# A fused spectral transformer layer on one core: eight reorderings, and the transform table's second low half on GpSimd

## What was changed

It changes the order of work, or the engine, in these places:

- ScalarE's conversion of the gate and up scales goes from within the head to the head's end.
- The second low half of the transform table is made by GpSimd; each half has a semaphore of its own.
- In the last tile of stage A the first low hidden half goes ahead of two spectral steps, and a weight fold goes behind the pair's last step.
- In the last tile of stage B all steps of the spectral product are VectorE's (`vector_spectrum`), and the decoding and splitting of the down weights are spread over the blocks 4 to 13 in another way.
- In the first tile of stage C one product goes from GpSimd to VectorE, and one wait of ScalarE's is for the decoded values and not for the split ones.
- At the end of each FFN tile the second transposed high half goes ahead of the last SiLU.
- At the end ScalarE's copy of block 2 goes ahead of the square of block 3, the first square has one wait less, GpSimd makes only the shift of the norm (128x1), and ScalarE makes the norm of blocks 0 to 2 by Identity with that shift as its bias.

```diff
@@ -159,7 +159,7 @@
 
 
 Z_SHARED = [n for n in Z_STEPS if n[:-1] in ("z_rr", "z_ii", "z_ri", "z_ir", "z_i", "zu_i")]
-POOL_C = {1: Z_SHARED[:2], 2: Z_SHARED[2:5], 3: Z_SHARED[5:6], 5: Z_SHARED[6:9], 6: Z_SHARED[9:]}
+POOL_C = {1: Z_SHARED[1:2], 2: Z_SHARED[2:5], 3: Z_SHARED[5:6], 5: Z_SHARED[6:9], 6: Z_SHARED[9:]}
 BETWEEN = (2, 5, 6)
 Z_MADE = ("zfix0", "zur1")
 IFFT_AFTER = {8: [0], 9: [1, 2], 10: [3]}
@@ -167,10 +167,15 @@
 ACT_C_LATE = {4: ["zhi0"], 7: ["zhi1"]}
 DVE_C_EARLY = {j + 1: [f"{n}{s}" for s in IFFT_AFTER[j] for n in ("y_lo", "y_hi", "stat", "aggr")] for j in IFFT_AFTER}
 DVE_C_EARLY[NI] = [n for n in DVE_C_EARLY[NI] if n not in ("stat3", "aggr3")]
-DVE_C_LATE = {2: ["zr0"], 3: ["zur0", "zfix0"], 5: ["zlo0"], 6: ["zr1", "zur1"], 7: ["zlo1"]}
+DVE_C_LATE = {1: ["zrr0"], 2: ["zr0"], 3: ["zur0", "zfix0"], 5: ["zlo0"], 6: ["zr1", "zur1"], 7: ["zlo1"]}
 DVE_C_END = ["stat3", "aggr3"]
 
-GU_CONVERT, DN_DECODE, DN_SPLIT = 3, 4, 5
+Z_VECTOR = [f"{z}{p}" for p in range(2) for z in ("z_rr", "z_ii", "z_ri", "z_ir", "z_i", "z_r", "zu_i", "zu_r", "fix_i")
+            if z != "fix_i" or p == 0]
+Z_VECTOR_AT = {1: Z_VECTOR[:4], 2: Z_VECTOR[4:9], 4: Z_VECTOR[9:13], 5: Z_VECTOR[13:15], 6: Z_VECTOR[15:]}
+GU_CONVERT = 3
+DN_DECODE = {4: [0], 5: [1], 6: [2], 7: [3], 8: [4], 9: [5, 6], 10: [7], 11: [8], 12: [9], 13: [10]}
+DN_LAST = {j: blocks[-1] for j, blocks in DN_DECODE.items()}
 GU_DECODE = {12: range(1), 13: range(1, 4), 14: range(4, 8), NH: range(8, NI)}
 
 
...
@@ -184,7 +189,7 @@
             pe.append(f"w2_{j - 1}")
         pe += PE_EXTRA.get(j, [])
         act += [f"relu{j}", f"hi{j}"] + (["tev2", "tev3"] if j == 0 else []) + ACT_EXTRA.get(j, [])
-        dve += ["zr0", "zur0", "zfix0"] if j == 4 else ["zr1", "zur1"] if j == 8 else []
+        dve += ["zrr0", "zr0", "zur0", "zfix0"] if j == 4 else ["zr1", "zur1"] if j == 8 else []
         dve += [f"lo{j}"] + DVE_EXTRA.get(j, [])
     pe += ["tr2", "tr3", f"w2_{NH - 1}"]
     act += [f"rhi{k}" for k in range(KT)]
...
@@ -223,7 +228,7 @@
         if j == 9:
             act += ["std", "to_silu1"]
     pe += [f"tr{k}" for k in range(KT)]
-    act += ["rhi0", f"silu{NI - 1}", "rhi1", "rhi2", "rhi3", f"hi{NI - 1}"]
+    act += ["rhi0", "rhi1", f"silu{NI - 1}", "rhi2", "rhi3", f"hi{NI - 1}"]
     pool += [f"mul{NI - 1}", f"lo{NI - 1}"]
     dve += [f"rlo{k}" for k in range(KT)]
     return pe, act, dve, pool
...
@@ -527,10 +545,10 @@
                 sp.wait_ge(dve_b, VB.at(t - 1, "rlo3"))
                 load_ug(t - 1, 0)
                 beside(0)
-                sp.wait_ge(pool_b, GB.at(t, Z_DONE[0]))
+                sp.wait_ge(*half_done(t, 0))
                 load_ug(t - 1, 1)
                 beside(1)
-                sp.wait_ge(pool_b, GB.at(t, Z_DONE[1]))
+                sp.wait_ge(*half_done(t, 1))
                 load_next()
                 for s in range(KT):
                     store_x1(t - 1, s)
...
@@ -586,6 +604,9 @@
 
         @block.gpsimd
         def _(pool):
+            pool.wait_ge(f_hi, 2)
+            nc.gpsimd.tensor_tensor(w_out(X_, 1, 1), quad(dft_raw[:, 1]), w_out(X_, 0, 1).bitcast(F32), ALU.subtract
+                                    ).then_inc(f_lo[1], 1)
 
             for w in range(1, len(WEIGHTS)):
                 pool.wait_ge(w_hi[1], made(w))
...
@@ -667,8 +696,8 @@
                 spectra(t, Z_STEPS)
 
 
-            spectra(NT - 1, Z_STEPS)
-
+            pool.wait_ge(pool_b, GB.at(NT - 2, Z_STEPS[-1]))
+            pool.sem_inc(pool_b, GB.size)
 
             def gated(t, j, between=()):
                 pool.wait_ge(act_c, AC.at(t, f"silu{j}"))
@@ -712,10 +741,8 @@
             tt(y_c[:, 2], y_c[:, 2], stage[:, 2], ALU.add).then_inc(fin_add, 1)
             for s in range(KT - 1):
                 pool.wait_ge(fin_rstd, s + 1)
-                if s == 2:
-                    pool.wait_ge(fin_add, 1)
-                nc.gpsimd.tensor_scalar(y_c[:, s], y_c[:, s], mv[:, s, 0:1], rstd[:, s:s + 1], ALU.subtract, ALU.mult
-                                        ).then_inc(fin_norm, 1)
+                nc.gpsimd.tensor_scalar(ssum[:, s:s + 1], mv[:, s, 0:1], rstd[:, s:s + 1], -1.0, ALU.mult, ALU.mult
+                                        ).then_inc(fin_shift, 1)
 
 
         @block.scalar
...
@@ -732,7 +759,8 @@
                 for i, ks in enumerate(chunks(w)):
                     act.wait_ge(w_dif if p else w_sum, made(w, i))
                     if w == 1:
-                        act.wait_ge(f_lo, KH)
+                        act.wait_ge(f_lo[0], 1)
+                        act.wait_ge(f_lo[1], 1)
                     if w >= 2:
                         act.wait_ge(wf_mm, KT * (w - 1))
                     nc.scalar.activation(wbuf_half(w, 0, p, ks), wraw(w, p, ks), ACT.Copy).then_inc(w_hi[p], 1)
@@ -761,15 +789,14 @@
                     spectral_hi(w, (0,))
                     weight_hi(w + 1, 1)
                     spectral_hi(w, range(1, KT))
-                    if w == 0:
-                        act.wait_ge(ld_cst, 64)
-                        nc.scalar.activation(gus[:, :], gus16[:, :], ACT.Copy, scale=1.0 / X_SCALE).then_inc(gu_scaled, 1)
                     if w in (1, 2):
                         first_operand_hi(range(2 * w - 2, 2 * w))
                 else:
                     spectral_hi(w, range(KT))
 
 
+            act.wait_ge(ld_cst, 64)
+            nc.scalar.activation(gus[:, :], gus16[:, :], ACT.Copy, scale=1.0 / X_SCALE).then_inc(gu_scaled, 1)
             act.wait_ge(w_sum, W_MADE)
             act.wait_ge(w_dif, W_MADE)
             last_reader = {}
...
@@ -922,17 +951,17 @@
                     nc.scalar.activation(gu16[:, gu_slot(i), 0:2], gu_raw(i).bitcast(F8).rearrange("q (h n) -> q h n", h=2),
                                          ACT.Copy, scale=FP4_BIAS).then_inc(prep_gu, 1)
 
-            def down_high(j):
-
-                i = j - DN_SPLIT
-                if 0 <= i < NI:
-                    act.wait_ge(wide_dn, i + 1)
-                    act.wait_ge(pe_b, PB.at(NT - 1, f"w2_{i}"))
-                    nc.scalar.activation(arena[:, dn_slot(i), 0], wide[:, :], ACT.Copy).then_inc(high_dn, 1)
+            def down_high(i):
+                act.wait_ge(wide_dn, i + 1)
+                act.wait_ge(pe_b, PB.at(NT - 1, f"w2_{i}"))
+                nc.scalar.activation(arena[:, dn_slot(i), 0], wide[:, :], ACT.Copy).then_inc(high_dn, 1)
 
             def decoded_values(j):
                 gate_up_values(j)
-                down_high(j)
+                if j - 1 in DN_LAST:
+                    down_high(DN_LAST[j - 1])
+                for i in DN_DECODE.get(j, ())[:-1]:
+                    down_high(i)
 
             mlp(NT - 1, True, lambda t: transposed_hi(lambda k: 6 + k % 2, pe_b, lambda n: PB.at(t, n), AB, act_b),
                 decoded_values)
@@ -948,7 +977,7 @@
                     else:
                         act.wait_ge(pool_c, GC.at(t, f"mul{j - 2}") if j >= 2 else GC.at(t - 1, f"mul{NI - 1}"))
                     if first and j < 2:
-                        act.wait_ge(*((prep_gu, NI) if i == 0 else (prep_dn, NI)))
+                        act.wait_ge(*((prep_gu, NI) if i == 0 else (wide_dn, NI)))
                     nc.scalar.activation(acc(j, i), ps[:, bank[first][name, j, 0]], ACT.Copy,
                                          scale=gus[:, 2 * j + i, 0:1]).then_inc(act_c, AC.step(f"{name}{j}_0"))
 
...
@@ -1053,7 +1082,7 @@
                         after_gate(t, j, False)
 
             def next_from_ring(t, first):
-                for ks in (range(1), range(1, KT)):
+                for ks in (range(2), range(2, KT)):
                     transposed_hi(lambda k: NBANK // 2 + k, pe_c, lambda n: PC.at(t, n), AC, act_c, ks)
                     if ks[0] == 0:
                         silu(t, NI - 1, first)
@@ -1087,7 +1116,8 @@
 
             def row_square(s):
                 act.wait_ge(last_rows, s + 1)
-                act.wait_ge(*((end_lo[1], 1) if s == 0 else (fin_sq, s)))
+                if s:
+                    act.wait_ge(fin_sq, s)
                 nc.scalar.activation(wrk[:, 5], ps[:, s], ACT.Square, scale=FP4_BIAS, accum_out=ssum[:, s:s + 1]
                                      ).then_inc(fin_sq, 1)
                 act.wait_ge(fin_sq, s + 1)
@@ -1100,12 +1130,22 @@
                 nc.scalar.activation(std[:, s:s + 1], mv[:, s, 1:2], ACT.Sqrt, bias=consts[:, C_EPS:C_EPS + 1]
                                      ).then_inc(fin_std, 1)
 
+            def row_norm_last(s):
+                act.wait_ge(fin_shift, s + 1)
+                if s == 2:
+                    act.wait_ge(fin_add, 1)
+                nc.scalar.activation(y_c[:, s], y_c[:, s], ACT.Identity, bias=ssum[:, s:s + 1], scale=rstd[:, s:s + 1]
+                                     ).then_inc(fin_norm, 1)
+
             for s in range(KT):
+                if s == KT - 1:
+                    act.wait_ge(fin_rr, 3)
```

(116 more changed lines are left out.)

## The computation

```python
x_hat = fft(x)                                   # x: (1, 2048, 512)
q, k, v = x @ Wq, fft(x @ Wk), fft(x @ Wv)
attn = cumsum(conj(fft(q)) * k * v, axis=-2)
x_hat = x_hat + attn
s_f, target = fft(x @ Ws), fft(x @ Wt)
t_args = conj(s_f) * x_hat
h = relu(concat(t_args.real, t_args.imag) @ W1 + b1) @ W2 + b2
x_hat = x_hat + target * complex(h[..., :d], h[..., d:]) - s_f * t_args
x = layernorm(x + real(ifft(x_hat)))
gate, up = x @ dequant_fp4(gate_up)              # (512, 2 * 1408)
y = (silu(gate) * up) @ dequant_fp4(down)        # (1408, 512)
x = layernorm(x + y / sqrt(mean(y * y) + 1e-6))
```

## Where the time went without the edit

| | us |
|---|---|
| median of 3 runs | 959.28 |
| the profiled execution, its own time | 960.75 |
| its span | 958.9 |
| TensorE (PE) busy | 934.9 (97%) |
| VectorE (DVE) busy | 649.0 (68%) |
| ScalarE (ACT) busy | 416.1 (43%) |
| GpSimd (POOL) busy | 247.8 (26%) |
| PE busy from 12 to 40 us | 24.79 of 28.00 |
| PE busy from 947.0 to 958.9 us | 0.00 of 11.90 |
| PE waits for the low half of a weight (L1136), 3 of them | 3.4 |
| PE waits for a low hidden half (L1209), 2 of them | 0.8 |

### Its profile

How to read it: one execution, slowest core, us unless ns; L and a number is a source line. 1 busy time by engine, 2 the same in 40 slices (tenths; PEclk the granted TensorE clock), 3 DMA queues, 4 the chain that set the end, 5 groups by cost and what they waited for, 6 DMA issues and landing times. The chain is left out here.

```text
span 958.9 us, 12892 instructions
## 1 busy us (share of the span) xinstructions
PE 934.9 (97%) x4334; PEld 700.7 (73%) x4334; DVE 649.0 (68%) x1101; ACT 416.1 (43%) x707; POOL 247.8 (26%) x202
## 2 busy tenths in 40 slices
PE   7999999999999999999999999999999999999994
PEld 6988888888878888888888887884566555555553
DVE  7978888988877665113321347567877787787786
ACT  5523333233334435223532345446437545545544
POOL 1400000001210002700360055004846443443444
PEclk9999999999999999999999999999999999999998
DMA  7222121025876001110210022121112102102002
GB/s 289 75 102 110 67 110 44 22 110 177 276 247 209 1 1 45 44 45 1 87 57 31 10 78 68 34 83 67 45 44 84 49 1 90 41 0 88 1 0 89
DMA packets 26593, 72.48 MB, mean 76 GB/s; under 512 B 2864, under 2 KB 5808, under 8 KB 25520
## 3 DMA queue, kind: packets, MB, share of 16 engines
q1 hardware_dynamic: 21936, 55.10, 15.9%
q0 software_dynamic: 4608, 16.78, 5.0%
HBM read 50.90 MB, written 20.97 MB: 75 GB/s over the span
## 5 line engine op out<-in xcount | busy, mean ns | idle before, releaser
L1479 DVE SCALAR_TENSOR_TENSOR praw<-ps,gus,praw 128x512 f32<-128x512 f32 x264 | 184.7, 746 | 46.0 <-PE ps L1808 44.4
L1209 DVE TENSOR_TENSOR hid<-act_h,hid 128x512 fp32r<-128x512 f32 x64 | 50.7, 792 | 182.7 <-ACT hid L815 182.7
L1629 PE MATMUL ps<-rhs,arena 128*128 128x512 f32 x416 | 162.1, 390 | 0.0
L1630 PE MATMUL ps<-rhs,arena 128*128 128x512 f32 x416 | 162.0, 389 | 0.0
L1631 PE MATMUL ps<-rhs,arena 128*128 128x512 f32 x416 | 161.9, 389 | 0.0
L1807 PE MATMUL ps<-x,gu 128*128 128x512 f16 x352 | 135.3, 384 | 1.4 <-DVE x L1424 1.2
L1808 PE MATMUL ps<-x,gu 128*128 128x512 f16 x352 | 133.4, 379 | 0.0
L809 ACT ACTIVATE act_h<-ps,consts 128x512 f32<-128x512 f32 x64 | 44.2, 690 | 193.0 <-PE ps L1631 189.7
L790 ACT ACTIVATE ev<-ps 128x512 f32<-128x512 f32 x96 | 56.9, 599 | 141.6 <-PE ps L1631 119.3
L1629 PE MATMUL ps<-arena 128*128 128x512 f32 (+1 forms) x224 | 113.1, 505 | 3.7 <-DVE arena L1136 1.7
L1629 PE MATMUL ps<-hid,arena 128*128 128x512 f32 x256 | 100.7, 393 | 2.4 <-ACT wrk L833 1.6
(11 more groups left out here) (203 smaller groups left out, 1707.3 us busy)
## 6 DMA issues: line engine op xcount, KB each, us to landing
raw_w<-w_d POOLq DMA_DIRECT2D x32, 512.0 KB, 5.2
stage<-xT_d SPq DMA_DIRECT2D x4, 1024.0 KB, 4.9
spill_t<-wrk SPq DMA_DIRECT2D x8, 512.0 KB, 3.1
spill_g<-ev SPq DMA_DIRECT2D x8, 512.0 KB, 3.7
spill_u<-wrk SPq DMA_DIRECT2D x8, 512.0 KB, 2.6
stage<-spill_t SPq DMA_DIRECT2D x4, 1024.0 KB, 6.4
stage<-spill_u SPq DMA_DIRECT2D x8, 512.0 KB, 3.6
stage<-spill_g SPq DMA_DIRECT2D x8, 512.0 KB, 4.5
```

The costliest lines, as they stand in the source:

```text
L1209: tt(hid[:, j % 2, 1], act_h[:, :], hid[:, j % 2, 0].bitcast(F32), ALU.subtract).then_inc(dve_b, VB.step(f"lo{j}"))
L1479: stt(acc(j, i), ps[:, bank[first][name, j, g]], gus[:, 2 * j + i, g:g + 1], acc(j, i), ALU.mult, ALU.add).then_inc(dve_c, VC.step(f"{name ...
L1629: nc.tensor.matmul(o, w_h, x_h, start=first, stop=False)
L1630: nc.tensor.matmul(o, w_h, x_l, start=False, stop=False)
```

## Expected

TensorE is busy 934.9 of 958.9 us, so only its idle stretches (head, seam waits, tail) can shorten. Gains of 3.4 + 1.7 + 0.8 + 0.2 + 0.3 = 6.4 us give about 952.9 us, range 951.0 to 955.3.

## Measured

Run time went down by 0.66%.

The changed kernel takes 953.13 us (median of 4 runs, 952.59 to 953.31), beside 959.5 us for the kernel before in the same comparison (4 runs). The ratio is 0.9934, with a 95% interval of 0.9918 to 0.9949: 6.4 us less.

A forecast was written before the change was run, and what follows sets the result against it.

The forecast's parts named there:

- the head: Kernel start, where TensorE follows VectorE's weight halves: moving a table half and the scale conversion saves about 1.7 us.
- the tail: After the last matmul: norms on ScalarE at about 0.65 us and an earlier copy bring the final store 3.4 us forward.
- The first hidden blocks of stage B: Near 288.5 us: an earlier first low half removes a 1.62 us wait, the next gives most back; 0.2 us net.
- Stage B's last tile: Last fused tile: spectral work on VectorE stops its multiply's stretching and removes 0.8 us of TensorE waits.
- The forecast's fear: Five hidden blocks: some 11 us of passes VectorE takes over delay TensorE, ending near 961 us; held unlikely (slower: 0.02).
- the ring turns and the scale wait: Passages between FFN tiles and one ScalarE wait in the first FFN tile: about 0.3 us gained together.

## Afterwards

### Why the prediction held as a whole, and why two of its terms did not

The forecast was 952.9 us, the sum of five gains of 6.4 us; 953.13 us was measured, 6.4 us under the 959.5 us of the kernel before. The largest term and its mechanism were right. That the rest of the sum came out too is luck: the head, forecast at 1.7 us, gave nearly nothing, and 2.9 us in the traces stand where the forecast had 0.3 us.

**The main cause: the tail, 3.4 us forecast, 3.5 us in the traces.** Behind the last matmul three norms stood on GpSimd at 2.06 us each, and the last stores waited for them. On ScalarE one takes 0.80 us. With these three norms alone put back on GpSimd the kernel took 955.88 us beside 958.72 us for the kernel before, so 3.5 of the 6.4 us were lost, and its stretch from the last matmul's start to the end of the span was 12.4 us instead of 9.1 us: 3.3 us. A norm was forecast at 0.65 us on ScalarE and took 0.80 us, and this is not hidden: ScalarE has no pause from the first norm (945.49 us) to the end of the third (948.08 us), and the deviation of block 3 waits behind the second norm. Even so the norms ended 6.0 us behind the last matmul's start, where the forecast had 6.1 us.

**The step that failed: the head, 1.7 us forecast, a loss of 0.15 us in the two traces and a gain of some 0.35 us over more of them.** The forecast added two things that VectorE would save: half of the 1.29 us pair of table passes, and 1.08 us of idle time that a conversion on ScalarE had caused.

The first has the wrong sign. VectorE became free at 6.2 us instead of 6.7 us, but its first weight sum, which waits for the weight's transfer, began at 6.83 us there and at 6.64 to 7.05 us in the other kernels with GpSimd's pass, against 6.62 us before. Beside GpSimd's subtraction the first weight sum then took 0.73 to 1.10 us in the six kernels that had it, and 0.42 us in the two that had not. In all six it ended 0.27 to 0.28 us behind GpSimd's pass, whenever it had begun: the chain now waited for GpSimd. The Trainium skill says the same of the two engines: on the page "SBUF — State Buffer", section "Who interferes with whom", a VectorE instruction with two inputs in SBUF contends with a GpSimd instruction that reads SBUF. The traces agree: both operands of the 0.77 us pass lie in SBUF. The first product came later, at 8.65 instead of 8.19 us. With the table half alone put back on VectorE it started at 8.32 us, and the kernel took 952.35 us, the same as the change within the intervals.

The second has the right size, but little of it is left. From the first product to matmul 400 it took 66.21 us before and 65.19 to 65.30 us in the four kernels that have GpSimd's pass and the moved conversion, and in whose second weight no half clock fell: 0.9 to 1.0 us less. The 0.46 us by which the first product came later go off again, and in the profiled changed kernel a stretch at half clock cost 0.6 to 0.7 us more (65.90 us). With the conversion put back (and one product in the first FFN tile with it) matmul 400 started at 74.58 us, where the five kernels that had it at the new place started it at 73.88, 73.91, 74.05, 74.10 and 74.55 us, and the kernel before at 74.40 us. VectorE's idle time was 0.25 us there and 1.08 us in the trace before: in both VectorE went on at 21.8 to 21.9 us, behind the scales' transfer, and a chain that starts later has less to wait. By the medians the whole head gained 0.35 us (74.40 less 74.05).

No forecast had the half clock. TensorE had a stretch of 3.4 us at half clock in the profiled changed kernel (granted clock 0.50 from 18 to 21 us, 16 matmuls instead of 28), which the trace of the kernel before has not. In the other kernels it stood at 9.1 to 12.8 us, at 16.5 to 19.5 us, or nowhere. TensorE had waited 1.7 us for a weight's low half shortly before it in two cases and 1.8 to 2.1 us for the first product in three; yet one kernel waited 2.07 us and stayed at full clock, and so did the kernel before with a wait of 1.67 us. What brings it is open. It cost VectorE 0.74 us of waiting in both kernels where it fell into the products of the second weight, and nothing that matmul 400 shows where it fell into those of the first. The Trainium skill, page "TensorE: Matmul & The Clock Gate", section "What's actually happening", says that the number of slow matmuls at a kernel's start varies from run to run; the traces agree, with full clock reached between 4.4 and 7.7 us.

**The first hidden blocks of stage B, 0.2 us forecast, 0.0 us in the traces.** The forecast said that an earlier first low hidden half takes away a wait of 1.62 us and that the next half, behind a moved weight fold, gives nearly all of it back. That is what happened: TensorE started that block 1.63 us ahead at 286.9 us, then waited 1.59 us at 294.1 us for the next low half, which came 0.6 us later than before.

**Stage B's last tile, 0.8 us forecast, 1.4 us in the traces.** The mechanism is right: with GpSimd's spectral passes beside it VectorE's multiply takes 1.68 us and not 0.69 us. The size was taken from TensorE's two waits for a low hidden half, which the profile put at 0.8 us in all. By the starts of the same matmuls these two places hold 1.35 of the 1.44 us, and with the spectral product alone put back on GpSimd 1.10 us were lost there. The forecast's fear, that the passes overload VectorE, did not come true: its first multiply of the decoding ended at 585.2 us instead of 587.5 us, and TensorE waits for no low hidden half of this tile.

**The step that was mis-sized the other way: the ring turns and the scale wait, 0.3 us forecast, and nothing for the rest; 2.9 us in the traces.** A ring turn is the passage from one FFN tile to the next, where ScalarE and VectorE split the transposed operand.

- The end of stage B gave 1.04 us, and no term of the forecast names it. The old order put the last decoding ahead of the last low hidden half, so ScalarE waited for it and split it ahead of the operand that the transpositions wait for. With the old order put back, and with it the wait of the first FFN tile, 1.04 us were lost at that place and nothing in the first FFN tile: this wait, the forecast's "scale wait", is worth nothing.
- The first FFN tile gave 0.71 us, and no term of the forecast names this either. GpSimd had made two products of 1.3 us in a row ahead of a gate product whose input was ready. With one of them put back 0.73 us were lost.
- The three turns from one FFN tile to the next gave 1.08 of the last 1.12 us. ScalarE makes two transposed high halves in one go (1.08 us) ahead of the SiLU, and TensorE's waits for the low half of a transposed operand fell from 1.2 us in 5 places to 0.4 us in 2. This part wasn't put back alone, so its size and its cause are only read from the two traces.

The terms read from the two traces add up to 7.7 us and the medians differ by 6.4 us. The profiled execution of the kernel before was 1.25 us over its median. Where that lies is open, and all terms of the two-trace comparison together have this much doubt.

### What to carry to other kernels

A saving on an engine counts from the time at which its next input is there: ask of every pass taken off a chain what that chain waits for next, and whether the engine that takes the pass slows the chain beside it. Behind the last matmul no matmul hides a pass, so three 2 us passes there were worth 3.3 us, more than any one reordering in the middle (1.4 us at most). Where TensorE is busy 97% of the time, compare the start of the same matmul in two traces: it shows that the loss sits at single matmuls (seven of them held 4.2 of the 4.3 us between the head and the tail), while the waits that the profile lists at these seven come to 2.8 us.

### What the runs showed that had not been expected

- A stretch of 3.4 us at half clock lies in the first 22 us in five of the eight traces, at different places, and in three traces there is none. It came without GpSimd's pass in one trace, and stayed away in another in spite of a pause of 2.07 us ahead of the first product.
- With 128x1 operands a GpSimd instruction takes 0.26 us, and with 128x512 the same kind takes 2.06 us; so a factor can stay on GpSimd when the pass over the data leaves it.
- Beside GpSimd's passes in stage B's last tile even VectorE's short 128x128 integer passes took 1.2 to 1.3 us and not 0.23 to 0.29 us: each was held back by about 1 us, as the 128x512 passes were (1.68 to 1.78 us and not 0.69 us).
